# Fourier pipelines of a four-layer image kernel: column transforms in 64-column and 32-column weight tiles, and weight loads spread over the steps

### What does this kernel compute?

```python
def _forward(x, wK, wQ, wV, wP, wM0, wM1, ...):      # layers 0 and 1
    xa = x.reshape(B * T, 1, H, W)
    xa_n = _inorm(xa)
    k = _fno_layer(xa_n, wK, wKs, bKs, (H // 2, W // 2))
    q = _fno_layer(xa_n, wQ, wQs, bQs, (H // 2, W // 2))
    v = _fno_layer(xa_n, wV, wVs, bVs, (H, W))
    scores = jnp.einsum('bhtd,bhsd->bhts', qs, ks) / np.sqrt(ks.shape[-1])
    out = jnp.einsum('bhts,bhsd->bhtd', jax.nn.softmax(scores, axis=-1), vs)
    projd = _fno_layer(out, wP, wPs, bPs, (H, W))
    attention = _inorm(projd + xa)
    an = _inorm(attention)
    m = _fno_layer(an, wM0, wM0s, bM0s, (H, W), norm, act=True)    # inner norm, skip, GELU
    m = _fno_layer(m, wM1, wM1s, bM1s, (H, W), norm, act=False)
    return _inorm(m) + attention

def _fno_layer(x, w, ws, bs, out_hw, norm_gb=None, act=False):
    skip = _resample(einsum('bchw,oc->bohw', x, ws) + bs, out_hw)
    xf = rfft2(x)                          # only the low frequencies meet a weight
    fno = irfft2(einsum(xf[low rows and columns], w))
    return act(inorm(fno) + skip)

x = x + layer0(_gn(x)); x = x + layer1(_gn(x))
x = x + layer2(_gn(x))     # upsample by 2, 12-tap filter, leaky ReLU, filter, downsample
x = x + layer3(_gn(x))     # rfft2, 32x32 channel product with a weight for every frequency, irfft2
```

### Which lines change?

Four groups of things change in layers 0 and 1, and one in the loads:

- `ga` (line 1229) computed both halves of the frequencies of one axis from 128 image columns by a 128-column weight tile and a 128-column moving matrix. It now computes 66 columns (cosine and sine of the non-negative half) and takes the image in two 64-column weight tiles, which write the two halves of PSUM's rows. The copy after it moves 264 columns and not 512. `gb` (line 1215) now makes the negative frequencies from the same data with a second matrix: twice as many matmuls, each with 32 weight columns, four to a group of rows. The negative frequencies come out in mirrored order, so the MLP weights are flipped once at the start and the return matrix is mirrored.
- The skip product (line 1104) and `to_rows` (line 1138) take two 64-column weight tiles in place of one of 128.
- ScalarE loads the table for Exp as soon as the middle part of the value weights is copied, and runs Exp ahead of the copy of the low part. The table for Sqrt is loaded once at the start.
- The last additions of a layer: units 4 and 5 are added on VectorE, and not on GpSimd.
- Layer 3's first 12 weight loads are each sent behind one step of layer 1's pipeline.

```diff
     t[:, C_E:C_E + 128] = np.r_[np.cos(ay).T, -np.sin(ay).T]
     twice = np.where(kx == 0, 1, 2)[:, None]
     t[:66, C_D:C_D + 128] = np.r_[twice * np.cos(ax).T, -twice * np.sin(ax).T]
-    t[:, C_ONE:C_ONE + 128] = 1 / 256
+    t[:, C_ONE] = 1 / 256
+    t[:, C_FB3:C_FB3 + 66] = np.c_[-s, -c]
+    t[:, C_FLIP:C_FLIP + 32] = np.tile(np.eye(32)[::-1], (4, 1))
+    mirrored = ay[:, np.r_[0:32, 63:31:-1]].T
+    t[:, C_COS:C_COS + 128], t[:, C_SIN:C_SIN + 128] = np.tile(np.cos(mirrored), (2, 1)), np.tile(np.sin(mirrored), (2, 1))
     flip = np.zeros((64, 64))
     flip[np.arange(64), -np.arange(64) % 64] = 1
     for at, sign in ((C_SR, 1), (C_SI, -1)):
...
             if k == 3:
                 dve.wait_ge(S["x2_done"], NU)
             elif k >= 1:
-                dve.wait_ge(S["x_done"], 3 * k)
+                dve.wait_ge(S["x_done"], 2 * k)
             for g in range(32):
                 last = nc.vector.bn_stats(sb[:, ST + g * 6:ST + g * 6 + 6], at(XR + 4 * g, [[128, NI], [1, 4]]))
             last.then_inc(S["stats_taken"], 1)
...
 
                 for a in range(2):
                     for part in range(2):
+                        if c < 3:
+
+                            sp.wait_ge(S["ga_psum"], NM + 4 * c + 2 * a + part + 1)
                         w = (io["w3r"], io["w3i"])[part]
                         src = bass.AP(tensor=w.tensor, offset=(a * 64 + c * KR) * 65, ap=[[NO * 8320, 32], [8320, NO], [1, KR * 65]])
                         lo = 64 * a + 32 * part
...
                     if second_round(i - 1) is not None:
 
                         q = second_round(i - 1)
-                        if q == 2:
+                        if q >= 2:
                             continue
-                        for k in (2 * q, 2 * q + 1) if q < 3 else (4, 5):
+                        for k in (2 * q, 2 * q + 1):
                             gp.wait_ge(S["out_ready"], NU * L + k + 1)
                             x, h = XR + 512 * k, HH + 512 * k
                             last = nc.gpsimd.tensor_tensor(sb[:, x:x + 512], sb[:, x:x + 512], sb[:, h:h + 512], add)
                         last.then_inc(S["x_done"], 1)
 
 
-            gp.wait_ge(S["x_done"], 6)
+            gp.wait_ge(S["x_done"], 2 * NL)
+            gp.wait_ge(S["out_ready"], NU * NL)
             nc.gpsimd.memset(at(XP, [[NP2, TC * NI], [NP2 - 1, 2]]), 0.0).then_inc(S["pads_ready"], 1)
             link(nc.gpsimd.memset(at(YB, [[NP2, 8 * (NB + 2)], [NP2 - 1, 2]]), 0.0), gp, "pool")
             nc.gpsimd.memset(at(YB + 4 * SLOT, [[NYB, 2], [9 * SLOT, 2], [1, SLOT]]), 0.0).then_inc(S["pads_ready"], 1)
...
 
         @block.scalar
         def _(act):
+            def load_table(function):
+
+                nc.scalar.activation(sb[:, SPARE:SPARE + 1], sb[:, EPSC:EPSC + 1], function)
+
             act.wait_ge(S["eps_set"], 1)
+            load_table(ACT.Sqrt)
             for L in range(NL):
                 whole_round(act, "act", 32)
                 if L == 0:
...
                     nc.scalar.activation(part(0), f, ACT.Copy).then_inc(S["hi_ready"], 1)
                 act.wait_ge(S["r1_ready"], L + 1)
                 nc.scalar.activation(part(1), f, ACT.Copy).then_inc(S["mid_ready"], 1)
+                load_table(ACT.Exp)
+                act.wait_ge(S["exp_in"], L + 1)
+                nc.scalar.activation(sb[:, SC:SC + 256], sb[:, SC:SC + 256], ACT.Exp).then_inc(S["exp_ready"], 1)
                 act.wait_ge(S["r2_ready"], L + 1)
                 nc.scalar.activation(part(2), f, ACT.Copy).then_inc(S["lo_ready"], 1)
-                act.wait_ge(S["exp_in"], L + 1)
-                nc.scalar.activation(sb[:, SC:SC + 256], sb[:, SC:SC + 256], ACT.Exp).then_inc(S["exp_ready"], 1)
 
 
                 def rows_copy(kp):
...
                         act.wait_ge(S["ga_psum"], k + 1)
                         if k >= 3:
                             act.wait_ge(S["gb_psum"], k - 2)
-                        nc.scalar.activation(sb[:, GR + 512 * (k % 3):GR + 512 * (k % 3) + 512], bank[0][:, :], ACT.Copy).then_inc(S["ga_ready"], 1)
+                        nc.scalar.activation(sb[:, GR + 264 * (k % 3):GR + 264 * (k % 3) + 264], bank[0][:, 0:264], ACT.Copy).then_inc(S["ga_ready"], 1)
                     if 0 <= i - AHEAD - 6 < NM:
 
                         m = i - AHEAD - 6
...
             for L in range(NL):
                 whole_round(pe, "pe", 32)
 
+                if L == 0:
+
+                    pe.wait_ge(S["params_loaded"], 80)
+                    for lo in (32, 96):
+                        last = mm(bank[6][lo:lo + 32, 0:264], cst(C_FLIP, 32, lo, lo + 32), sb[lo:lo + 32, WM:WM + 264], start=True, stop=True)
+                    last.then_inc(S["wm_psum"], 1)
 
                 for u in range(NU):
                     k = L * NU + u
...
                     if u >= 2:
                         pe.wait_ge(S["skip_used"], k - 1)
                     for j in range(4):
-
-                        last = mm(bank[4 + u % 2][:, 128 * j:128 * j + 128], at(XT + 4 * u + j, [[32, 128]]), sb[:, MT:MT + 128], start=True, stop=True)
+                        for half in range(2):
+                            rows = at(XT + 4 * u + j + 32 * 64 * half, [[32, 64]])
+                            last = mm(bank[4 + u % 2][64 * half:64 * half + 64, 128 * j:128 * j + 128], rows, sb[:, MT:MT + 128], start=True, stop=True)
                     last.then_inc(S["skip_psum"], 1)
 
 
...
                     cols = 2 if kp < NKP - 1 else 1
                     for half in range(2):
                         for j in range(cols):
-                            o = YR + 192 * (2 * kp + j) + 64 * half
-                            last = mm(bank[4 + kk % 2][:, 64 * half + 32 * j:64 * half + 32 * j + 32], sb[:, o:o + 128], cst(C_STK, 32), start=True, stop=True)
+                            for part in range(2):
+                                o, c = YR + 192 * (2 * kp + j) + 64 * (half + part), 64 * half + 32 * j
+                                last = mm(bank[4 + kk % 2][64 * part:64 * part + 64, c:c + 32], sb[:, o:o + 64], cst(C_STK, 32), start=True, stop=True)
                     last.then_inc(S["sy_psum"], 1)
 
                 rep(0)
...
                         for pair in range(2):
                             for ri in range(2):
                                 for half in range(2):
-                                    o = GR + 512 * (k % 3) + 128 * (2 * pair + half) + 64 * ri
-                                    c = 66 * pair
-                                    last = mm(bank[1][64 * half:64 * half + 64, c:c + 66], sb[:, o:o + 64], cst((C_FB1, C_FB2)[ri], 66),
-                                              start=ri == 0, stop=ri == 1, skip_group_check=True)
+                                    for negative in range(2):
+                                        o = GR + 264 * (k % 3) + 66 * (2 * pair + half) + 33 * ri + negative
+                                        c, row = 66 * pair, 64 * half + 32 * negative
+                                        last = mm(bank[1][row:row + 32, c:c + 66], sb[:, o:o + 32], cst((C_FB1, (C_FB2, C_FB3)[negative])[ri], 66),
+                                                  start=ri == 0, stop=ri == 1, skip_group_check=True)
                         last.then_inc(S["gb_psum"], 1)
                     if 0 <= i - AHEAD < NM:
                         m = i - AHEAD
...
                         if m >= 1:
                             pe.wait_ge(S["ga_ready"], k)
                         for j in range(4):
-                            o = (XA if m < NU else FF) + 512 * (m % NU) + 128 * j
-                            last = mm(bank[0][:, 128 * j:128 * j + 128], sb[:, o:o + 128], cst(C_FA, 128), start=True, stop=True)
+                            for half in range(2):
+                                o = (XA if m < NU else FF) + 512 * (m % NU) + 128 * j + 64 * half
+                                last = mm(bank[0][64 * half:64 * half + 64, 66 * j:66 * j + 66], sb[:, o:o + 64], cst(C_FB1, 66), start=True, stop=True)
                         last.then_inc(S["ga_psum"], 1)
                     if 0 <= i - AHEAD - 6 < NM:
                         m = i - AHEAD - 6
...
                 head_factors(L, 1)
                 dve_rstd(dve, 32)
                 L_(v.tensor_scalar(sb[:, S0:S0 + 32], sb[:, RS:RS + 32], par(L, P_G), None, mult))
+                if L == 0:
+                    dve.wait_ge(S["wm_psum"], 1)
+                    for lo in (32, 96):
+                        link(v.tensor_copy(sb[lo:lo + 32, WM:WM + 264], bank[6][lo:lo + 32, 0:264]), dve, "dve")
                 for u in range(4):
                     dve.wait_ge(S["x2_psum"], L * 4 + u + 1)
                     v.tensor_tensor(at(X2 + 8 * u, [[NI, NX2], [1, 8]]), pat(2 + u, 0, [[1, NX2], [NX2, 8]]), at(S0 + 8 * u, [[0, NX2], [1, 8]]), mult).then_inc(S["x2_ready"], 1)
...
 
                     n = 4 * m + n
```

(29 more changed lines are left out.)

### What does the profiler show before the change?

One profiled execution on the slowest core, in us unless ns is written; L12 is line 12 of the kernel. 1 busy time (PEld: TensorE's weight loads), 2 busy tenths in 40 slices (PEclk: granted clock), 3 DMA queues, 4 the chain that ended last, 5 costly groups with the idle time before them and its releaser, 6 DMA issues.

```text
span 856.4 us, 20145 instructions; the slowest of 8 cores (843.0 to 856.4 us)
## 1 busy us (share of the span) xinstructions
PE 663.9 (78%) x8068; PEld 495.8 (58%) x8068; DVE 564.2 (66%) x1583; ACT 246.8 (29%) x602; POOL 333.2 (39%) x486
## 2 busy tenths in 40 slices
PE   0598499989999716876999999984059998487896
PEld 0474466669888616636566798874013333366894
DVE  3868578846758979794899577697853332844451
ACT  0312102223456633111122236755102221241110
POOL 3547258842634475370788346346100000100000
PEclk9898799989989557797999899975559999699998
DMA  7672202121000004921111490000099980087501
GB/s 188 182 91 65 59 20 49 48 87 13 4 5 4 2 10 117 101 58 47 30 50 50 87 207 10 2 2 0 13 215 224 194 136 2 0 162 144 108 12 32
DMA packets 114158, 60.58 MB, mean 71 GB/s; under 512 B 61126, under 2 KB 104753, under 8 KB 113937
## 3 DMA queue, kind: packets, MB, share of 16 engines
q1 hardware_dynamic: 111762, 58.20, 34.0%
q10 hardware_dynamic: 2304, 1.10, 0.6%
HBM read 47.59 MB, written 8.72 MB: 66 GB/s over the span
## 4 chain that ended last, share of the span: by engine, by line
PE 57%; DVE 21%; ACT 6%; POOL 5%; DMA 3%; SPq 3%; issue 3%; ACTq 1%; DVEq 0%
PE bank L1159 6%; PE bank L1126 5%; PE bank L1351 4%; PE bank L1369 3%; PE bank L1104 3%; PE bank L1229 3%; PE bank L1138 3%; PE bank L1274 3%; PE bank L1188 2%; DVE low_columns L396 2%; PE bank L1294 2%; PE bank L1289 2%; PE bank L1197 2%; DMA x_tiles<-scratch_x 2%; PE bank L1086 2%
## 5 line engine op out<-in xcount | busy, mean ns | idle before, releaser
L779 POOL TENSOR_TENSOR columns<-columns 128x128 f32<-128x128 f32 (+1 forms) x264 | 118.8, 451 | 69.0 <-DVE columns L1528 66.7
L1528 DVE TENSOR_TENSOR columns<-bank,columns 128x384 f32<-128x384 f32 (+1 forms) x264 | 124.5, 543 | 15.7 <-PE bank L1126 15.6
L672 POOL TENSOR_TENSOR columns<-columns 128x132 f32<-128x132 f32 (+4 forms) x70 | 51.8, 740 | 120.0 <-DVE columns L1578 91.3
L791 POOL TENSOR_TENSOR low_columns<-low_columns 128x8 f32<-128x8 f32 (+1 forms) x32 | 64.0, 2005 | 14.9 <-DVE low_columns L369 13.1
L340 PE MATMUL bank<-low_columns 128*128 128x8 f32 (+2 forms) x72 | 15.1, 330 | 69.7 <-DVE low_columns L396 56.0
L1126 PE MATMUL bank<-columns,low_columns 96*128 96x384 bf16 (+1 forms) x264 | 62.5, 334 | 6.1 <-DVE columns L1528 1.8
L1159 PE MATMUL bank<-columns 128*32 128x128 f32 (+1 forms) x1584 | 58.1, 281 | 0.8 <-POOL columns L779 0.8
L934 ACT ACTIVATE columns<-bank,low_columns 128x128 f32<-128x128 f32 x128 | 48.1, 455 | 25.6 <-PE bank L1242 17.6
L340 PEld LDWEIGHTS bank<-low_columns 128*128 128x128 f32 x72 | 13.5, 263 | 71.8 <-DVE low_columns L396 36.3
L828 POOL MEMSET columns<- 128x4160 f32 x1 | 3.6, 3564 | 126.9 <-DVE low_columns L1754 126.9
L1476 DVE TENSOR_TENSOR columns<-columns,bank 128x1024 f32<-128x1024 f32 x42 | 48.1, 1215 | 4.8 <-PE bank L1086 4.8
(11 more groups left out here) (216 smaller groups left out, 1465.2 us busy)
## 6 DMA issues: line engine op xcount, KB each, us to landing
x_tiles<-scratch_x SPq DMA_DIRECT2D x28, 268.0 KB, 8.1
columns<-in_w3r SPq DMA_DIRECT2D x14, 520.0 KB, 10.1
columns<-in_w3i SPq DMA_DIRECT2D x14, 520.0 KB, 11.3
columns<-scratch_xb SPq DMA_DIRECT2D x32, 192.0 KB
scratch_xn<-columns SPq DMA_DIRECT2D x8, 512.0 KB, 3.7
columns<-scratch_xn SPq DMA_DIRECT2D x8, 512.0 KB, 11.4
x_tiles<-scratch_x SPq DMA_DIRECT2D x32, 67.0 KB, 5.3
low_columns<-in_x SPq DMA_DIRECT2D x4, 512.0 KB, 7.2
```

The lines of the kernel that those rows point to most:

```text
L672: link(nc.gpsimd.tensor_tensor(o, a, b_, op), gp, "pool")
L779: nc.gpsimd.tensor_tensor(form(1), form(0), form(1), add).then_inc(S["comb_ready"], 1)
L791: nc.gpsimd.tensor_tensor(r, r, at(ROOT, [[0, n]]), ALU.pow).then_inc(S["rstd_ready"], 1)
L1528: v.tensor_tensor(sb[:, o:o + n], bank[(0, 1, 2, 7)[c % 4]][:, 0:n], sb[:, x:x + n], mult).then_inc(S["bx_ready"], 1)
```

### How long did it take before?

| part of the span, us | PE busy | DVE busy | ACT busy | POOL busy | granted clock | what runs |
|---|---|---|---|---|---|---|
| 60 to 100 | 24.35 | 30.76 | 7.71 | 26.15 | 0.83 | layer 0: scores, softmax |
| 100 to 150 | 47.74 | 38.05 | 7.04 | 30.03 | 0.93 | skip product, then attention and values |
| 150 to 200 | 46.90 | 34.32 | 12.57 | 28.22 | 0.90 | attention and values |
| 200 to 250 | 47.53 | 32.73 | 23.54 | 25.70 | 0.90 | pipeline |
| 250 to 300 | 41.41 | 41.72 | 32.01 | 24.15 | 0.78 | pipeline, its last steps |
| 300 to 320 | 2.31 | 15.81 | 7.02 | 15.04 | 0.50 | end of layer 0, next group norm |
| 500 to 550 | 46.92 | 35.55 | 29.11 | 29.38 | 1.00 | layer 1: pipeline |
| 550 to 600 | 34.70 | 42.04 | 28.47 | 25.62 | 0.68 | pipeline, its last steps |
| 650 to 856 | 170.93 | 87.60 | 40.78 | 3.56 | 0.93 | layers 2 and 3 |

### Faster or slower?

The kernel now needs 3.3% less time.

The changed kernel took 833.34 us, the median of 4 runs (824.44 to 845.31), against 861.82 us for the kernel before in its 4 runs (856.01 to 868.84). The ratio is 0.9668, with a 95% interval of 0.961 to 0.9727: 28 us faster. The ratios in this document leave out the runs in which some cores stood at a lower granted clock, as cores 0 and 4 did in this kernel's profiled run (843.2 and 841.8 us at 0.840 and 0.844, against 808.2 to 828.3 us on the other six).

The account below looks back on a forecast made before the run. TensorE's pace was taken to set the step in the pipelines and attention product. Gains of 4 + 9 + 7 + 4 + 2 = 26 us, counted as 23, gave 835.5 us, range 822 to 848.

Parts of the forecast that it names:

- five terms: Whole kernel: gains of 4 + 9 + 7 + 4 + 2 = 26 us, of which 23 us were counted.
- The skip product and to-rows: Layers 0 and 1: 64-column tiles at 75 ns save 9 us; to-rows at 88 ns a pair saves 9.6 us, 7 counted.
- The pipeline's matmuls: Pipelines: ga falls from 38.6 to 22.5 us, gb rises from 22.5 to 33.3 us at 32.5 ns; net 5 us.
- About half of this lies on the path: Pipelines: about half the ga, gb and copy saving shortens the path, as the last steps hang on VectorE: 4 us.
- The shorter copy: Pipelines: ScalarE's shorter copy cuts part of the 6.2 us that ga idles behind it.
- Spreading the weight loads changes nothing, as no one waits for them: Layer 3's weight loads, spread out: no effect on the time, 0 us in the sum.
- Exp and the tables: Softmax before the skip product: early table load and Exp ahead of the copy save up to 2.9 us a layer; 4 us for both.
- The layers' ends: Layer ends: moving additions off GpSimd saves about 2 us a layer, one 0.7 us addition joins the path; 2 us in all.

### Why was the prediction right in its sum, and which of its steps missed?

The prediction was 835.5 us in a range of 822 to 848; measured were 833.34 us. It rested on five terms.

**The main cause.** The kernel is 28 us faster, and the larger half of this is the skip product and to-rows (the transform behind the attention product), whose matmuls now use two 64-column weight tiles in turn: with these two alone put back to 128-column tiles the kernel was 15 us slower (849.31 us, ratio 0.9847 to before, where the changed kernel has 0.9668). The forward transforms of the pipelines, `ga` and `gb`, together with the spread weight loads are worth 4 us by themselves: added alone to the kernel before they gave 858.21 us, a ratio of 0.9955 (0.9929 to 0.998). The spread loads are needed for it: with the loads sent together again, layer 1's pipeline in the changed kernel took 111.2 us and not 102.3 us, and the kernel 839.12 us at best. The last 9 us are what the order of Exp (5.5 us) and the ends of the layers (3.5 us) show in their stages, from the kernel with `ga`, `gb` and the spread loads alone to the changed one; no run had either of them alone.

**The skip product and to-rows, forecast at 9 and 7 us: near.** The estimated pace of the strided 64-column tiles was 75 ns, and it is 81 ns: 8 us of TensorE's time, and the stage fell from 14.2 to 10.0 and 10.7 us, 7.7 us in both layers. To-rows fell from 32.6 to 21.5 us, 11.1 us, of which the stages of attention and values show 2.5 and 4.8 us. So 15.0 us came of the 16 us.

**The pipeline's matmuls, forecast to net 5 us of TensorE: mis-sized.** The prediction priced gb's 1024 instructions of 32 columns at 32.5 ns, the pace of another 32-column line in layer 3, and so had gb grow by 11 us. It didn't grow: 21.6 us for 22.5 us, 21 ns an instruction. The net is 16.6 + 0.9 = 17.5 us, more than three times the forecast.

The step that missed is the choice of the row for the price. That row, line 1369, takes four 32-column tiles in turn, as the new gb does, so neither the width nor the order sets it apart; its moving columns lie 65 elements apart, and those of gb next to one another. The kernel before had rows with 32-column tiles in turn and moving columns next to one another, in the product of attention and values:

```profile
L1159 PE MATMUL bank<-columns 128*32 128x128 f32 x1536 | 57.0, 283 | 0.8 <-POOL columns L779 0.8
...
L1159 PE MATMUL bank<-columns 128*32 128x64 f32 x48 | 1.1, 223 | 0.0
```

With 128 moving columns that is 37 ns, from which 66 columns come to 19 ns (an estimate), and with 64 it is 23 ns (1.1 us / 48) and a mean of 223 ns, where line 1369 has 32.5 ns and 298 ns for the same shape. That the distance of 65 elements costs the difference is the likely reading; no run changed it alone.

That the tiles take turns is needed for the 21 ns: with the loops of gb turned round, so that instructions of one tile follow one another, the same 32 took 1.45 us and not 0.68 us, and the kernel 16 us more. In the changed kernel the four instructions for four tiles start 4 to 10 ns after one another, though each takes 223 ns, and the next four start about 60 ns after the first of them. The Trainium skill, in "TensorE: Matmul & The Clock Gate", Part 3: Packing small matmuls, says that matmuls on different row or column tiles run concurrently; the 21 ns against 45 ns agree.

**"About half of this lies on the path", 4 us: a little under half, of a larger sum.** At full clock the 15 steps between the first and the last `ga` of a layer take 62.6 us after and 65.9 us before: 3.3 us less a layer, 6.6 us in all, or 0.38 of the 17.5 us. Beyond this, what the pipelines show depends on where the granted clock falls to half. Their medians fell by 7.6 us in layer 0, where seven of the eight cores had a half-clock stretch in the middle before and five of the eight have none after, and by 3.6 us in layer 1. Layer 1's pipeline began at a granted clock of 0.67 on average on all cores before, and at 1.00 on six of eight after; these are the same matmuls at its start on core 5, first before, then after:

```profile
474.43 1.57 PE L1188 MATMUL bank<-low_columns,columns 128*66 128x128 f32 x8 [0.38 <-ACT columns L886]
...
476.68 1.97 PE L1188 MATMUL bank<-low_columns,columns 128*66 128x128 f32 x8 [0.68 <-ACT columns L918]
```

```profile
441.79 1.09 PE L1212 MATMUL bank<-low_columns,columns 128*66 128x128 f32 x8 [0.39 <-ACT columns L902]
...
443.56 1.09 PE L1212 MATMUL bank<-low_columns,columns 128*66 128x128 f32 x8 [0.68 <-ACT columns L934]
```

From the stage's start to the first `ga` core 5 took 10.3 us before and 7.8 us after. Other cores of the changed kernel lose 3 to 13 us to a half-clock stretch in the middle, which is why its pipelines range from 99.8 to 116.0 us. The shorter copy, which the prediction let share in this, is worth nothing: with ScalarE's copy after `ga` back at 512 columns the kernel took 831.09 us, ratio 0.9674, and in the changed kernel `ga` still idles 5.8 us behind the copy, for 6.2 us before.

**"Spreading the weight loads changes nothing, as no one waits for them": wrong.** No semaphore waits for them, but TensorE stopped beside them for want of instructions, by the trace. With the new ga and gb alone the kernel took 863.39 us, a ratio of 1.0022, nothing gained. Layer 0's pipeline was 7.7 us shorter and layer 1's 6.3 us longer, since there TensorE stopped twice within a group, for 1.7 and 3.4 us, while 12 loads of 520 KB kept the DMA engines full, and worked at half clock for part of the time after that. No block of instructions had been fetched for 20 us (463.7 to 484.0 us by the trace). The kernel before has nearly as long a pause (475.8 to 494.6 us) and no stop; it runs 299 matmul and weight-load instructions in its pause where this one runs 463, which is the likely reason. With each load behind a step the stops are gone on all eight cores and that pipeline is back at 105.6 us, and with the loads sent together in the changed kernel they are there again. So that the loads cause the stops is shown both ways; that they do it by holding up the fetch of instructions is read from the times in the trace. The new ga and gb need the spread loads. Whether spread loads gain anything with the old ones was not run. The Trainium skill, in "Runtime: NRT & Kernel Launch", Instruction fetch mechanics, says that each engine fetches its own instructions through a DMA queue in blocks of 16 KiB while it runs, and calls the cost mostly hidden; the trace has such blocks of 16,384 bytes, and here the cost was not hidden: 5.2 us on each core.

**The same kind of stop takes 3 us away in layer 3, which the prediction left out.** Layers 2 and 3, whose code is unchanged, took 254.6 us and not 251.6 us, and this is layer 3 (128.2 us for 125.1 us). There TensorE waits on "issue" for 8.4 to 10.0 us after the change and 5.4 to 8.6 us before, by core (medians 9.1 and 6.8 us). Its timeline on core 5, after and then before, with the two longest stops after, of 2.51 and 4.92 us; before has this one of 2.68 us and another of 2.42 us as its longest:

```profile
738.78 1.39 PE L1377 MATMUL bank<-columns 128*64 128x130 f32 x22
742.67 0.89 PE L1377 MATMUL bank<-columns 128*64 128x130 f32 x12 [2.51 <-issue]
743.49 3.69 PE L1395 MATMUL bank<-columns 128*32 128x64 f32 x115
752.11 0.73 PE L1395 MATMUL bank<-columns 128*32 128x64 f32 x15 [4.92 <-issue]
```

```profile
787.82 2.28 PE L1351 MATMUL bank<-columns 128*64 128x130 f32 x38
790.02 1.88 PE L1369 MATMUL bank<-columns 128*32 128x64 f32 x55
794.58 1.72 PE L1369 MATMUL bank<-columns 128*32 128x64 f32 x50 [2.68 <-issue]
```

The DMA view of after from 739.6 to 749.2 us has again full engines and no instruction queue; the next block was fetched at 749.3 us, and TensorE went on at 752.1 us:

```profile
DMA  7213957999999996899989999999999999999898
...
q1 hardware_dynamic: 1264, 1.88, 95.8%
```

With ga and gb alone in the kernel before, layer 3 took 127.8 us too, so the rise comes with them. That the added instructions shifted the places where the blocks end is the likely reason; no run moved them alone.

**Exp and the tables, forecast at 4 us: 5.5 to 7 us by the stages.** From the group norm to the skip product layer 0 took 85.2 us before and 80.0 us after, and layer 1 79.2 and 77.4 us; two kernels with ga and gb changed and Exp as before took 84.0 and 83.3 us in layer 0 and 79.6 us in layer 1. No run had this part alone, and among the kernels that have it this stretch of layer 1 lies between 76.5 and 81.6 us, so the figure is rough.

**The layers' ends, forecast at 2 us: 3.5 us.** The stretch from the pipeline's end to the next group norm fell from 15.7 to 14.4 us and from 16.3 to 14.1 us, and stayed at 15.7 and 16.3 us in both kernels that kept the additions on GpSimd. The reading was right: VectorE's 1.22 us operation beside GpSimd's additions takes 0.28 us now. What the added addition costs is not seen apart.

So part of the agreement is luck. By the stages the terms came to about 37 us and not to 26 us: 7 for Exp, 15 for the skip product and to-rows, 11 for the pipelines and 3.5 for the layers' ends. Layer 3 took 3 us back, and the time, which is that of the slowest core, fell by some 5 us less than the stages of the median core. The prediction had taken 3 us off its sum of 26 us without naming a reason.

### What carries over to other kernels?

Price a narrow weight tile from a row that matches in width, moving columns, their distance in memory and the order of the tiles: a row that differed chiefly in the distance was half again too dear here. Let tiles of different column groups take turns, as one tile's instructions in a row paced at half the speed. Before you double an engine's instruction count, look at what the DMA engines do in that stretch: a burst of loads that no one waits for can stop the engine for want of instructions, and sending one load per step cost nothing that the runs show. An "issue" gap in the middle of a matmul group beside a full DMA share is the sign of it.

### What did the runs show of the hardware that was not expected?

- Four 32-column tiles in turn pace at 21 ns an instruction with 66 moving columns in float32, and at 45 ns when one tile's instructions follow one another; two 64-column tiles in turn pace at 43 ns. With 64 moving columns next to one another four tiles pace at 23 ns, and with 64 that lie 65 elements apart at 32.5 ns.
- With the DMA engines full, instruction blocks were fetched 20.3 us apart in layer 1's pipeline and 9.9 us apart in layer 3, and TensorE stopped for 1.7 to 4.9 us at a time, resuming 2.8 to 3.3 us after the next block's start (484.0 to 487.0, 493.8 to 496.7, 739.4 to 742.7, 749.3 to 752.1 us).
- A stop of 3.4 us was followed by work at half clock for part of the time (a granted clock of 0.69 on average over the next 10 us), which cost about as much again as the stops: one step took 10.8 us and the next 5.5 us, where they take 4.2 and 4.0 us, and the 15 steps of the pipeline took 72.2 us for 62.6 us, of which the two stops are 5.1 us.
